# A graph network kernel: edge bias through turned features, a fourth TensorE tile every third step, one sum per step over both halves

### Which function is being tuned?

```python
# second network: DEPTH = 4 layers share one w
w = (gelu(gelu(edge_attr @ kW1 + kb1) @ kW2 + kb2) @ kW3 + kb3).reshape(-1, 16, 16)
for i in range(4):
    msg = einsum('ei,eio->eo', nodes[src], w)
    agg = segment_sum(msg, dst, n) * inv_deg
    nodes = gelu(agg + nodes @ root_W[i] + root_b[i])
# third network: two plain sums of x[src] with small dense layers
# fourth network: one layer
w = (relu(efeat @ W1 + b1) @ W2 + b2).reshape(E, 16, 16)
msg = einsum('ei,eio->eo', h[src], w)
agg = segment_sum(msg, dst, N)
```

### What does the change do?

For p = 1 to 4 the bias of the edge matrices leaves the weight matmuls. Instead TensorE turns the gathered features (turn_x), ScalarE copies them to SBUF (copy_xt), and turn_in adds a block-diagonal bias matrix times the turned features to the turned messages in PSUM. In every third step of p = 2, 3, 4 and 7 TensorE picks four tiles and GpSimd fetches four, where it was three and five. The two sums over the products of a step become one over both halves. The turned messages, features and sums of these passes share one PSUM bank, with waits to match; the lags of ScalarE's copies change.

```diff
--- before.py
+++ after.py
@@ -36,7 +36,7 @@
 L0, L1, L2, L3 = 0, 1, 1 + DEPTH, 3 + DEPTH
 
 
-W_ROOT, W_1A, W_1B, W_2A, W_2B, NWM = 0, 4, 5, 6, 7, 8
+W_ROOT, W_1A, W_1B, W_2A, W_2B, W_EDGE, NWM = 0, 4, 5, 6, 7, 8, 9
 B_ROOT, B_1A, B_1B, B_2A, B_2B, B_BIAS, B_GAMMA, B_BETA, NBR = 0, 4, 5, 6, 7, 8, 9, 10, 11
 
 K_ID, K_IOTA, K_SHIFT, K_WRAP, K_VALID = 0, P, 2 * P, 3 * P, 4 * P
@@ -62,7 +62,9 @@
 def tiles_by_pe(p, b=0):
     if plain(p):
         return 6 if b == 2 else 5
-    return 2 if p == 1 else 3
+    if p == 1:
+        return 2
+    return 4 if b == 2 else 3
 
 
 def tiles_by_pool(p, b=0):
@@ -289,19 +291,20 @@
         at[0] = 0
 
         hb = [take(CH) for _ in range(3)]
-        prod = [take(2 * CH) for _ in range(2)]
+        prod = take(4 * CH)
         m6 = [take(CH // 2, R6).bitcast(bf16) for _ in range(2)]
         h1 = [take(CH) for _ in range(2)]
         h3 = h1
         keys = [take((6 if b == 2 else 5) * P // 2).bitcast(f16) for b in range(3)]
         hot = [take(NG * (6 if b == 2 else 5) * P // 2).bitcast(bf16) for b in range(3)]
-        apart = take(NG * 3 * P // 2).bitcast(bf16)
+        apart = take(NG * 4 * P // 2).bitcast(bf16)
         picked = take(6 * GF)
         msg = [take(RW) for _ in range(3)]
         run = [take(P) for _ in range(3)]
         ysum = [take(RW) for _ in range(3)]
         xs = [take(NG * GF // 2).bitcast(bf16) for _ in range(3)]
         xs_r = take(CH)
+        xt = [take(P) for _ in range(3)]
         yg, agg = take(NF), take(NF)
         lrow, lmv = take(F, R), take(NF, R)
         assert at[0] <= at_keep
@@ -321,16 +324,18 @@
         ps_h1, ps_h2 = bank(4), bank(5)
         ps_in = bank(7, RW)
 
+        ps_xt = bank(7, RW + P)[:, RW:RW + P]
+
         def ps_out(p):
-            return bank(7, RW) if p == 1 else bank(5, RW)
+            return bank(5, RW) if plain(p) else bank(7, CH)[:, 2 * RW:3 * RW]
 
         def ps_g(p, b, k):
 
-            first = (((0, 1), (2, 3), (4, 6))[b] if plain(p) else (6,))[k // 3]
+            first = (((0, 1), (2, 3), (4, 6))[b] if plain(p) else (6, 5 if p == L3 else 4))[k // 3]
             return psum[:, first * CH + (k % 3) * GF:first * CH + (k % 3 + 1) * GF]
 
         def ps_picks(p, b, k, n):
-            first = (((0, 1), (2, 3), (4, 6))[b] if plain(p) else (6,))[k // 3]
+            first = (((0, 1), (2, 3), (4, 6))[b] if plain(p) else (6, 5 if p == L3 else 4))[k // 3]
             return psum[:, first * CH:first * CH + n * GF].rearrange("p (k f g) -> p k f g", f=F, g=GROUP)
 
         ps_t, ps_o = bank(4), bank(5)
@@ -354,6 +359,7 @@
         apart_ready = sem("apart_ready")
         hot_ready, picks_ready, picked_ready, pick_done = sem("hot_ready"), sem("picks_ready"), sem("picked_ready"), sem("pick_done")
         msg_ready = sem("msg_ready")
+        xt_ready, xt_copied = sem("xt_ready"), sem("xt_copied")
         in_ready, scan_done, out_ready, y_copied = sem("in_ready"), sem("scan_done"), sem("out_ready"), sem("y_copied")
         y_stored = sems("y_stored", 3)
         keep_loaded = sem("keep_loaded")
@@ -674,6 +680,8 @@
                             pool.wait_ge(in_ready, s_ + (steps_before(p) - 2))
                         else:
                             pool.wait_ge(w_free, s_ * 2 + (halves_before(p) - 2))
+                            if p < L2:
+                                pool.wait_ge(xt_ready, s_ + (steps_before(p) - 2))
                     pool.nop(nofuse=True)
                     for k in range(tiles_by_pool(p, b)):
                         pool.indirect_dma_start(
@@ -789,9 +797,8 @@
                 act.dma_start(h2_d[bass.ds(s_ * 2 + h, 1), :, :].rearrange("o p n -> (o p) n"), hb[q]).then_inc(n_stored[q], 16)
 
             def hots_apart(p):
-                m = tiles_by_pe(p)
-
                 def stage(s_, h, b, r):
+                    m = tiles_by_pe(p, b)
                     act.wait_ge(key_loaded[b], (turns(p, r, b) + 1) * 16)
                     if started(s_, 1) or p > 2:
                         act.wait_ge(hot_ready, s_ + steps_before(p))
@@ -819,6 +825,16 @@
                     s.copy(ysum[b], ps_out(p)).then_inc(y_copied, 1)
                 return copy
 
+            def copy_xt(p):
+                def copy(s_, h, b, r):
+                    act.wait_ge(xt_ready, s_ + steps_before(p) + 1)
+                    if started(s_, 2):
+                        act.wait_ge(scan_done, s_ + (steps_before(p) - 1))
+                    if started(s_, 3):
+                        act.wait_ge(in_ready, s_ + (steps_before(p) - 2))
+                    s.copy(xt[b], ps_xt).then_inc(xt_copied, 1)
+                return copy
+
             def store_y(p):
                 def store(s_, h, b, r):
                     act.wait_ge(y_copied, s_ + steps_before(p) + 1)
@@ -830,10 +846,10 @@
             for p in range(1, L2):
                 act.wait_ge(nodes_ready, p)
                 if p == 1:
-                    half_steps(act, [(gelu1, 0, None), (gelu2, 1, None), (store_h2, 2, None),
+                    half_steps(act, [(gelu1, 0, None), (gelu2, 1, None), (store_h2, 2, None), (copy_xt(p), 6, 0),
                                      (copy_y(p), 10, 0), (store_y(p), 11, 0)])
                 else:
-                    half_steps(act, [(hots_apart(p), 0, 0), (copy_y(p), 10, 0), (hots(p), 1, 0), (store_y(p), 11, 0)])
+                    half_steps(act, [(copy_xt(p), 8, 0), (hots_apart(p), 0, 0), (copy_y(p), 13, 0), (hots(p), 1, 0), (store_y(p), 13, 0)])
                 copy_zt()
                 fn(nodes[:, 0:NF], t1[:, 0:NF], ACT.Gelu_apprx_tanh)
             fn(st[:, 3, :], st[:, 2, :], ACT.Sqrt)
@@ -854,7 +870,7 @@
                     act.wait_ge(w_ready, s_ * 2 + (halves_before(L3) + h - 1))
                 s.activation(h3[h][:, 0:CH // 2], ps_h1[:, 0:CH // 2], ACT.Relu).then_inc(h3_ready, 1)
 
-            half_steps(act, [(relu3, 2, None), (hots_apart(L3), 0, 0), (copy_y(L3), 12, 0), (hots(L3), 1, 0), (store_y(L3), 13, 0)])
+            half_steps(act, [(relu3, 2, None), (hots_apart(L3), 0, 0), (copy_y(L3), 11, 0), (hots(L3), 1, 0), (store_y(L3), 12, 0)])
             fn(fs[:, 3, :], fs[:, 2, :], ACT.Sqrt)
             fn(st[:, 3, :], st[:, 2, :], ACT.Sqrt)
 
@@ -953,19 +969,37 @@
                         pe.wait_ge(pick_done, n + 1)
                         sent = xg3[:, b, :]
                     else:
-                        pe.wait_ge(msg_ready, s_ * 2 + halves_before(p) + 2)
+                        pe.wait_ge(msg_ready, s_ + (halves_before(p) // 2 + 1))
                         sent = msg[b]
                     if started(s_, 1) or p > 1:
                         pe.wait_ge(scan_done, n)
-                        if p == 1:
+                        if not plain(p):
                             pe.wait_ge(y_copied, n)
-                    te.transpose(ps_in, sent, ident).then_inc(in_ready, 1)
+                    if p < L2:
+                        pe.wait_ge(xt_copied, n + 1)
+                        te.matmul(ps_in, sent, ident, start=True, stop=False)
+                        te.matmul(ps_in, nw[:, W_EDGE, :], xt[b], start=False, stop=True).then_inc(in_ready, 1)
+                    else:
+                        te.transpose(ps_in, sent, ident).then_inc(in_ready, 1)
+
+                def turn_x(s_, h, b, r, p=p):
+                    n = s_ + steps_before(p)
+                    pe.wait_ge(xg3_loaded[b], rows_in(p, r, b))
+                    pe.wait_ge(pick_done, n + 1)
+                    if started(s_, 1) or p > 1:
+                        pe.wait_ge(xt_copied, n)
+                    if started(s_, 3):
+                        pe.wait_ge(scan_done, n - 2)
+                        pe.wait_ge(y_copied, n - 2)
+                    te.transpose(ps_xt, xg3[:, b, :], ident).then_inc(xt_ready, 1)
 
                 def turn_out(s_, h, b, r, p=p):
                     n = s_ + steps_before(p)
                     pe.wait_ge(scan_done, n + 1)
                     if started(s_, 1) or p > 1:
                         pe.wait_ge(y_copied, n)
+                    if p < L2:
+                        pe.wait_ge(xt_copied, min(s_ + 3, S) + steps_before(p) if isinstance(s_, int) else n + 3)
                     te.transpose(ps_out(p), run[b], ident).then_inc(out_ready, 1)
 
                 def first(s_, h, b, r):
@@ -989,8 +1023,7 @@
                     pe.wait_ge(w_free, s_ * 2 + (halves_before(p) + h + 1))
                     for k in range(TPC):
                         o = ps_w[h][:, k * W:(k + 1) * W]
-                        te.matmul(o, hb[q][:, k * P:(k + 1) * P], kw3_sb[:, :], start=True, stop=False)
-                        last = te.matmul(o, ones_low[:, :], bias_rows[:, 0, 0:W], start=False, stop=True)
+                        last = te.matmul(o, hb[q][:, k * P:(k + 1) * P], kw3_sb[:, :], start=True, stop=True)
                     last.then_inc(w_ready, 1)
 
                 def hidden3(s_, h, b, r):
@@ -1019,9 +1052,9 @@
                 pe.wait_ge(xs_ready, p)
```

(25 more changed lines are left out.)

### Where does the old version spend its time?

One profiled execution on the slowest core, in us unless ns is written; L12 is line 12 of the kernel. 1 busy time (PEld: TensorE's weight loads), 2 busy tenths in 40 slices (PEclk: granted clock), 3 DMA queues, 4 the chain that ended last, 5 costly groups with the idle time before them and its releaser, 6 DMA issues. The chain is left out here.

```text
span 6842.3 us, 149994 instructions
## 1 busy us (share of the span) xinstructions
PE 5576.6 (82%) x42499; PEld 4018.6 (59%) x42499; DVE 5966.8 (87%) x6901; ACT 3076.0 (45%) x5200; POOL 5025.5 (73%) x4657
## 2 busy tenths in 40 slices
PE   5567776767676599997999799979997996968885
PEld 3333333334343366664888588858886896955553
DVE  6799999999999777775999799979997996959996
ACT  4455666666666433332444344435443000015553
POOL 8888777777777566665777677767776776767775
PEclk8788889898989799998999899989998998979998
DMA  4344444454545433332444344434443332322221
GB/s 127 111 140 150 156 162 157 160 159 159 160 158 161 118 99 100 99 99 74 117 117 117 85 113 117 117 84 115 117 118 83 76 78 54 78 43 52 53 52 35
DMA packets 821079, 747.15 MB, mean 109 GB/s; under 512 B 307526, under 2 KB 568513, under 8 KB 820732
## 3 DMA queue, kind: packets, MB, share of 16 engines
q1 hardware_dynamic: 447868, 346.07, 19.2%
q10 hardware_dynamic: 237552, 311.17, 13.0%
q0 software_dynamic: 135568, 88.78, 8.1%
HBM read 427.63 MB, written 317.85 MB: 109 GB/s over the span
## 5 line engine op out<-in xcount | busy, mean ns | idle before, releaser
L679 POOL DMA_INDIRECT xg<-node_table,idx x3166 | 3018.0, 953 | 1181.4 <-issue 867.1
L992 PE MATMUL psum<-kw_sb,arena 128*128 128x256 f32 x6464 | 1802.5, 381 | 0.0
L944 PE MATMUL psum<-arena 128*128 128x144 bf16 x22410 | 1531.1, 228 | 188.5 <-ACT arena L810 121.3
L944 PEld LDWEIGHTS psum<-arena 128*128 128x128 bf16 x22410 | 1448.8, 98 | 295.3 <-issue 240.4
L1320 DVE TENSOR_REDUCE arena<-arena 128x64 f32<-128x1024 f32 x1010 | 1222.1, 1210 | 204.3 <-PE psum L962 203.9
L1311 DVE TENSOR_TENSOR arena<-psum,xg 128x1024 f32<-128x1024 f32 x1010 | 1225.3, 1213 | 94.3 <-PE psum L993 57.5
L562 POOL DMA_INDIRECT xg<-in_x_rep,idx x808 | 1094.1, 1354 | 258.4 <-issue 220.0
L992 PEld LDWEIGHTS psum<-kw_sb,arena 128*128 128x128 f32 x6464 | 993.7, 192 | 384.1 <-issue 96.6
L1151 DVE TENSOR_TENSOR_SCAN arena<-arena 128x1026 f32<-128x1026 f32 x404 | 948.3, 2385 | 99.9 <-POOL arena L573 99.5
L880 PE MATMUL psum<-arena,wa_sb 128*128 128x512 f32 x808 | 577.0, 854 | 488.9 <-DVE arena L1124 486.2
L819 ACT COPY arena<-psum 128x128 f32<-128x128 f32 x707 | 185.9, 263 | 1676.5 <-PE psum L969 1639.6
(11 more groups left out here) (211 smaller groups left out, 6174.4 us busy)
## 6 DMA issues: line engine op xcount, KB each, us to landing
softmax_sums<-arena ACTq DMA_DIRECT2D x202, 1024.0 KB, 5.8
arena<-edge_hidden SPq DMA_DIRECT2D x606, 256.0 KB
arena<-start_mask SPq DMA_DIRECT2D x202, 256.0 KB, 3.8
edge_hidden<-arena ACTq DMA_DIRECT2D x202, 256.0 KB
xg<-node_table,idx POOLq DMA_INDIRECT x3166
running_sums<-arena ACTq DMA_DIRECT2D x707, 64.0 KB
arena<-src_key SPq DMA_DIRECT2D x404, 96.0 KB
arena<-ef_parts SPq DMA_DIRECT2D x1212, 21.0 KB
```

Of the source, the lines that this page charges most:

```text
L679: pool.indirect_dma_start(xg3[:, b, k * F:(k + 1) * F], None, tables[p], bass.IndirectOffsetOnAxis(ap=idx3[:, b, k:k + 1], axis=0)).then_i ...
L944: last = te.matmul(ps_g(p, b, k), hot[b][:, (j * m + k) * P:(j * m + k + 1) * P], xs[part][:, j * GF:(j + 1) * GF], start=(j == 0 and part ...
L992: te.matmul(o, hb[q][:, k * P:(k + 1) * P], kw3_sb[:, :], start=True, stop=False)
```

### How fast was the old version?

| | |
|---|---|
| median of 3 executions | 6840.03 us (6839.43 to 6845.28) |
| profiled execution | 6844.13 us, span 6842.3 us |
| VectorE (DVE) busy | 5966.8 us (87%) |
| TensorE matmul (PE) busy | 5576.6 us (82%) |
| GpSimd (POOL) busy | 5025.5 us (73%) |
| ScalarE (ACT) busy | 3076.0 us (45%) |
| mean granted TensorE clock | 0.918 of full speed |

### What happened to the run time?

The kernel now needs 14.2% more time.

The changed kernel took 7811.23 us (median of 4, 7797.0 to 7829.07) against 6839.73 us: 1.142 times the time of before, 95% interval 1.1395 to 1.1447. The profiled execution has a span of 7803.9 us and a mean granted clock of 0.885 (before 0.918).

What follows compares the result with a forecast made beforehand. Layers two to four, with TensorE, VectorE and GpSimd about equally full, would become bound by a wait loop: 770 us more, perhaps 20 for clock, minus 50 in the first and 30 in the last layer; 7550 us expected, between 7370 and 7720.

Steps and rivals of the forecast that it cites:

- The loop: Layers two to four: weights, keys, absolute values, copy of sums, then TensorE's turns wait in a circle; 6.0 us before the copy.
- The length of the loop, 8.7 to 8.85 us: Layers two to four: step rises from 6.3 us, adding 2.55 us in 303 steps, 770 us.
- 20 us in all for a lower clock: A lower TensorE clock may add 20 us to the loop's 770 us.
- The other terms: Besides the clock: loop 770 us more, first layer 50 us less, last layer 30 us less.
- The other side, 6700 us with the loop open: Keys run a step further ahead, loop never closes: 0.2 us less in 303 steps, 6700 us; faster had chance 0.09.
- Merging two sums saves under 0.1 us: VectorE, layers two to four: one sum for two saves under 0.1 us a step, given back by the fourth tile.
- TensorE is relieved: Layers two to four: eight bias matmuls leave TensorE, three small ones come in.
- the fourth tile: Layers two to four: on VectorE it gives back the under 0.1 us saved by merging two sums.
- First layer, 50 us less: First layer, 8.4 us a step: eight bias matmuls out, three small in, minus 0.5 us in 101 steps.
- Last layer, 30 us less: Last layer, keys issued further ahead: a third of a gather less a step, minus 30 us.
- the bank of the fourth tile costs nothing: The PSUM bank used for the fourth tile was claimed to cost no time.

### Why was the prediction right about the loop and wrong about its length?

The main cause of the measured outcome is a loop of waits in layers two to four. SyncE issues the keys of a step behind a load that waits for TensorE's first-half weights; ScalarE puts the absolute values of those keys ahead of a copy of sums that are long ready; and TensorE's next turns, ahead of its next first-half weights, now wait for that copy. In one step of layer three the copy started at 4607.87 us, though the turn that makes its sums had run at 4604.22 us. With the loop alone built into the old kernel (the copy of the sums and its store later in ScalarE's order, and one wait), it took 7832 us against 6844 us; the changed kernel took 7811 us. With the two copies moved two half steps forward in the changed kernel it took 6994 us, and with only SyncE's order changed 6997 us. Of the 1043.6 us that layers two to four lose, 771.8 us are left when TensorE's idle time in the loop is filled and its clock stays at 1.00; the other 271.8 us are the lower clock.

Point by point:

- **The loop, forecast from program orders and one old timeline: right.** The forecast put the turn behind keys, absolute values and copy, at 6.0 us behind the weights plus the copy. The trace of the changed kernel shows the keys issued after 1.05 us, absolute values to 5.70 us, and the turn at 5.99 us, about 0.5 us sooner than forecast. The Trainium skill, page "PSUM — Partial Sum Buffer", section "Engine vs sequencer instructions", says that ScalarE's queue is strict FIFO. By that rule a copy whose data is ready still stands behind the activations ahead of it, and the traces agree: the copy starts at 4607.87 us, as the absolute values of 4606.34 us end.
- **The length of the loop, 8.7 to 8.85 us: this is the step that failed.** It priced the weights behind the wait at full speed, 1.7 us, and gave 20 us in all for a lower clock. At full clock that price holds: from their start to the start of the gather the weights take 1.73 us. But in the trace eight weight instructions took 1.89 us ahead of 2.04 us of idle and 3.32 us behind it, and the granted clock was 0.87 over the stretch, where before it was 1.00. That is a mix of 2.4 and 1.2 GHz: in 62 of 85 steps read the weights behind the gap took 2.7 to 3.7 us. The slower weights make the loop longer, and the gap comes back in the next step. With 36 unread matmuls put into each gap the clock was 1.00 and the kernel took 7539 us, 273 us less; 2.55 us a step over before were then left, just what had been forecast for the loop at full clock. So the mis-sized term is the clock: 20 us forecast, about 270 us measured. The other terms came within 10 us of their forecast, so the clock alone carries the time out of the range that ended at 7720 us. The Trainium skill, page "TensorE: Matmul & The Clock Gate", section "What's actually happening", says that a gate passes all or half of the clock pulses, by how busy the engine has been. The trace agrees, as the same eight instructions take 1.89 us in some places and up to 3.67 us in others.
- **The other side, 6700 us with the loop open: wrong.** Opened in two independent ways, the kernel still took 6994 and 6997 us. "Merging two sums saves under 0.1 us" counted VectorE's own work, of which it saves 0.14 us (one sum of 2.275 us for two of 1.209), and not its order. In the old order the first half's sum, 1.21 us, ran between the two scales while TensorE made the second half's weights. Merged, both sums, 2.28 us, run behind the second scale, in a chain of scan, copy of the turned features, turn of the sums, weights, scale, sum and scan that takes about 7 us a step. From the kernel with the early copies, putting two sums back took 203 us off layers two to four; giving the turned features a bank of their own, without the shared bank's waits, took 116 us off.
- **"TensorE is relieved": right, but the gain did not reach the step.** Bias matmuls gone make each half's weights 2.17 - 1.73 = 0.44 us shorter, 0.88 us a step; the added turns and the bias product take back about 0.48 us, and the fourth tile, 2.25 instead of 1.69 us of gather in every third step, 0.19 us. That is an estimate of 0.2 us less on TensorE. With the loop open and two sums a step (6870 us in all), steps of three gathered tiles took 5.99 and 6.08 us, where before they took 6.25; but the step held up by the fourth tile took 6.97 us, and the mean was 6.33 us. The forecast gave the fourth tile under 0.1 us on VectorE. It takes VectorE 0.22 us more for the product and 0.15 us more for its sum, and 0.6 us of waiting for the longer gather, which is about 0.3 us a step in the mean. That the fourth tile is the cause is read from this trace; no run leaves it out.
- **First layer, 50 us less: right.** It took 43 us less, with TensorE busy 700 of 700 us before and after. Weights shorter by 0.88 us and turns longer by 0.48 us make 0.4 us in 101 steps, which fits. The merged sum has no part in it: with two sums put back the layer took as long.
- **Last layer, 30 us less: right in size by luck, wrong in cause.** It took 39 us less. A third of a gather less was named as the cause; but with the four tiles kept and only the two sums put back it took 760 us, 38 us more than the 722 of before. Here the one sum is what gains, 77 us: VectorE's idle time ahead of the picks, in which it waits for TensorE's gather, is 41.4 us in 400 us with two sums and 1.2 us with one. In the old kernel it was 24.5 us. The forecast's "the bank of the fourth tile costs nothing" named only the bank; the bank, the longer gather, the moved copies and the new waits together cost 38 us here. Which of them does was not separated.

### What carries over to other kernels?

When a change adds a wait between engines that each run a fixed order, follow the wait through every in-order queue behind it, the DMA-issuing one too, until it comes back: if it does within one step, its length is the new step, however small the work. A fused operation is priced by where its parts stood: a half that filled a wait is free, and moving it behind that wait can cost up to its full time (here 0.67 us a step for a sum of 1.21 us), while on another pass with another chain the same fusion may gain. Where a new wait lets TensorE go idle, price the work behind it at half clock too (here 2.7 to 3.7 us instead of 1.89 in most steps). And an engine that is relieved shortens the step only as far as the next engine allows, here VectorE with 6.1 us of work in 6.33.

### What did the runs show of the hardware that was not expected?

With gaps of up to 3.6 us, 2.4 us in the mean, in steps of some 10 us, the granted clock of long stretches was 0.87 instead of 1.00, and work without any use, 36 bf16 matmuls of 128 columns a step in the gap, brought it back to 1.00 and made the kernel 273 us faster. The last layer of the changed kernel, with TensorE busy 473.67 of 500 us, was granted 1.00:

```profile
7150.00:7650.00 500.00, 473.67 (x4658) 323.80 (x4654) 498.39 (x527) 315.67 (x581) 372.01 (x392) 1.00 0.27 57
```
